# A transformer block on eight cores: the first group's output products and their weights move to earlier heads

## The chip, the cores and the metric

The kernel runs on 8 cores of one Trainium2 chip, each core with a sequence half of its own and no traffic between cores. Time is the device time of the slowest core, in microseconds (us). A core has TensorE (PE, with its weight loads as PEld), VectorE (DVE), ScalarE (ACT), GpSimd (POOL) and SyncE (SP), which issues the DMAs here.

## The reference, cut to what matters

One conditioned transformer block in f32: B = 4 sequences of 1024 tokens, C = 512, 16 heads of 32.

```
mod = silu(c) @ ada_w.T + ada_b             # shift, scale and gate for both halves
h   = layernorm(x) * (1 + scale_msa) + shift_msa
q, k, v = split(h @ qkv_w.T + qkv_b)
a   = softmax(q @ k.T * HD**-0.5, masked) @ v          # 16 heads
x   = x + gate_msa * (a @ proj_w.T + proj_b)
h   = layernorm(x) * (1 + scale_mlp) + shift_mlp
x   = x + gate_mlp * (gelu(h @ fc1_w.T + fc1_b) @ fc2_w.T + fc2_b)
```

## The kernel before

Each core owns 512 of the 1024 tokens of one sequence (QT = 4 tiles of 128) and sees all 1024 keys (TT = 8 tiles). Products that need f32 accuracy from faster passes are made of a high and a low part; others, the output product among them, are plain f32.

After the normalization and the first pieces of q, k and v comes a loop over 16 heads. Heads are counted here as the code counts them, i = 0 to 15, so the change's "heads twelve and thirteen" are i = 11 and 12. Four heads make a group g = 0 to 3. Every engine has its own list of instructions, written out in order, and semaphores between them. In head i:

- TensorE turns the maxima of head i + 1 (`turn_maxima`), then goes through eight key tiles kt = 0 to 7. Each has one `key_scores` product (L1124) into one of two banks. Between them lie the query scores of head i + 2 (`query_scores`, L1109, one per query tile, after kt 0, 1, 2 and 4), the weighing of values (`weigh`, L1137), and what a table of slots (i, kt) adds: pieces of later q and k (heads 0 to 8), denominators and joins of a group (heads 5, 9 and 13), output products (`project`, L1212).
- ScalarE takes the exponential of each key tile (L635). At slots of its own (`EARLY_SLOTS`) it casts the first three MLP weight tiles to their high part (`early_high`, L622).
- VectorE first copies out the turned maxima of head i + 1 (`turn_out`, L807 and L809), then takes the four maxima of head i + 2 (`maximum`, L801), then what the head number adds.
- GpSimd sums the exponentials of each head in three long additions (L469, L472, L475), then, behind head 14, makes the low parts of MLP weights (L461).
- SyncE copies the two rows of maxima for head i + 1 into `q_st` (`load_max_rows`, L313), and issues the other loads at places fixed by the head number. All of its DMAs go to one hardware queue.

Three waits matter. `key_scores(i, 0)` waits for the rows of head i to have landed. `query_scores(i + 2, 1)` writes the bank that the turned maxima stand in, so it waits for `turn_out(i + 1)`. And `turn_out(i + 1)` writes a buffer that the row copies of head i read, so it waits for those to have landed.

The output product is `attn.T @ w_proj`, four parts g by four tiles t into four banks, with w_proj multiplied by the gate beforehand. In the kernel before, the 1 MB load of w_proj is issued by SyncE in head 11, VectorE multiplies all four parts in head 14, nine of the sixteen products lie at slots of heads 14 and 15 and seven behind the last head. x (already with the gated bias, added by GpSimd in heads 6 to 9) is added by an identity product on TensorE for tiles 0 and 1, and by VectorE (`late_residual`, L972) for tiles 2 and 3. Behind the last head, `project(2, LATE_TILES[0])` is issued ahead of the last group's products, which wait for VectorE's last division.

SyncE's order around the change:

```
                if i == 10:
                    sp.wait_ge(piece_full, 3 * G)
                    load_raw(0)
                if i == 11:
                    sp.dma_start(w_proj[:, :, :], wproj).then_inc(wproj_loaded, 16)
                if i == 12:
                    load_raw(1)
```

`load_raw(n)` loads 1 MB of MLP weights. In heads 10 and 11 SyncE also sends the second group's denominators through HBM: it stores them (`den_dram`, L386), waits for the store, loads them as columns (L388), and a head later stores the inverses (`inv_dram`, L392), waits, and loads them spread (L395).

Of the kernel before, what the change touches and what calls it, by code (L numbers as in the profile page):

```python
# [28 lines left out]
P = 128  # L29
# [29 lines left out]
PROJECT_FROM = 14  # L59
TERMS = 3  # L60
KEPT = 2
LATE_TILES = range(QT - 3, QT)
# [5 lines left out]
PROJECT_SLOTS = [(HEADS - 2, kt) for kt in range(3, TT)] + [(HEADS - 1, kt) for kt in (0, 2, 4, 7)]  # L68
EARLY = 3
EARLY_SLOTS = ([(12, 1), (12, 6), (12, 7), (13, 1)], [(14, kt) for kt in range(1, TT, 2)], [(15, kt) for kt in range(1, TT, 2)])  # L70
# [13 lines left out]
def block_kernel(nc, x, cond_t, mask, ada_t, ada, ada_b, wqk, qk_b, wv, v_b, wproj, proj_b, wfc1, fc1_b, wfc2, fc2_b, out):  # L84
# [4 lines left out]
    with ExitStack() as ctx:  # L89
# [155 lines left out]

        wproj_gated, residual_ready, proj_full, x1_ready, last_x1_ready = sem("wproj_gated"), sem("residual_ready"), sem("proj_full"), sem("x1_ready"), sem("last_x1_ready")
# [12 lines left out]
        def _(sp):  # L259
# [89 lines left out]
            for i in range(HEADS):  # L349
# [32 lines left out]
                for g in SPREAD_AT:  # L382
# [6 lines left out]
                    if i == SPREAD_AT[g] + 1:  # L389
# [4 lines left out]
                        for h in range(HG):  # L394
                            sp.dma_start(den_inv[h * HD:(h + 1) * HD, g % 2, :], inv_dram[h:h + 1, :].broadcast_to((HD, OWN))).then_inc(inv_loaded, 16)  # L395
                if i == 10:

                    sp.wait_ge(piece_full, 3 * G)
                    load_raw(0)
                if i == 11:  # L400
                    sp.dma_start(w_proj[:, :, :], wproj).then_inc(wproj_loaded, 16)
                if i == 12:
                    load_raw(1)
# [295 lines left out]
        def _(dve):  # L699
# [192 lines left out]

            def high_weights(n):
# [12 lines left out]
            for i in range(HEADS):  # L906
# [24 lines left out]
                if ahead < HEADS:  # L931
                    for qt in range(1, QT):
                        maximum(ahead, qt)
                        if qt == 1 and filled and filled[1] == 0:
                            queries_split(filled[0])
                if i == MODS_AT:
# [6 lines left out]
                if i == PROJECT_FROM:  # L943

                    dve.wait_ge(wproj_loaded, 16)
                    dve.wait_ge(gates_loaded, 16)
                    for g in range(G):
                        nc.vector.tensor_tensor(w_proj[:, g, :], w_proj[:, g, :], gates[:, 0, :], ALU.mult).then_inc(wproj_gated, 1)
# [19 lines left out]
            def late_residual(t):  # L968

                dve.wait_ge(proj_full, t + 1)  # L970
                dve.wait_ge(residual_ready, t + 1)
# [69 lines left out]
        def _(pe):  # L1041
# [139 lines left out]
            def denominators(g):  # L1181
# [4 lines left out]
                else:  # L1186
                    pe.wait_ge(joined_copied, g)
# [17 lines left out]
            def project(g, t):  # L1205
# [6 lines left out]
                last = nc.tensor.matmul(big_banks[t], attn[:, g, t * P:(t + 1) * P], w_proj[:, g, :], start=g == 0, stop=g == G - 1)  # L1212
# [71 lines left out]

            def add_residual(t):
                pe.wait_ge(residual_ready, t + 1)
# [154 lines left out]
```

## Time and profile before

| | |
|---|---|
| Time, median of 3 runs | 329.98 us (329.72 to 331.68) |
| The profiled execution's own time | 328.08 us |
| Its span, slowest core (core 7) | 326.3 us (all cores 322.8 to 326.3) |
| PE, DVE, ACT, POOL busy | 299.2, 201.7, 156.6, 196.6 us |

The profiled execution is 1.9 us below the median, and 1.8 us of it lie outside the span. Busy time is a mean over stages with different limits; the heads 9 to 15, which the change touches, lie at about 155 to 216 us on core 7.

### The profile page before, as it was taken

What the parts mean: (1) busy time and instruction counts of PE and PEld (TensorE: products, weight loads), DVE (VectorE), ACT (ScalarE), POOL (GpSimd) and SP (SyncE); (2) the same over time, 40 slices, a digit from 0 to 9 for tenths busy, and PEclk for the clock granted to TensorE, in tenths of its full rate; (3) what the DMA queues carried; (4) which work ended last, traced back from release to release, by engine and by line L of the source; (5) the groups of instructions that cost most, each with busy time, mean ns of one, the idle gap of its engine ahead of it and who ended that gap; (6) DMA issues with size and microseconds to landing.
All of it is one profiled execution on the core that took longest, in us unless ns stands there. A gap on an engine that the chain in (4) does not pass through costs nothing.

```text
span 326.3 us, 3964 instructions; the slowest of 8 cores (322.8 to 326.3 us)
## 1 busy us (share of the span) xinstructions
PE 299.2 (92%) x1387; PEld 187.4 (57%) x1387; DVE 201.7 (62%) x276; ACT 156.6 (48%) x282; POOL 196.6 (60%) x117
## 2 busy tenths in 40 slices
PE   2679999779799999899999999999799999999995
PEld 2247887546355544465444433423488888888884
DVE  5559769866878767667766677706627961602523
ACT  1486554226656656655576858643538304114000
POOL 5036099306877769989699989997003993510600
PEclk9999999899999999999999999999999999999999
DMA  6989975102542183016234660035200303000002
GB/s 166 298 304 301 332 168 128 63 4 64 128 109 65 41 228 88 4 36 156 64 75 132 195 225 1 0 109 194 84 3 0 129 5 126 0 1 2 0 32 97
DMA packets 11110, 33.91 MB, mean 104 GB/s; under 512 B 3497, under 2 KB 4033, under 8 KB 8783
## 3 DMA queue, kind: packets, MB, share of 16 engines
q1 hardware_dynamic: 11090, 33.65, 35.0%
q8 instruction: 11, 0.18, 0.2%
q14 instruction: 9, 0.07, 0.1%
HBM read 22.98 MB, written 1.09 MB: 74 GB/s over the span
## 4 chain that ended last, share of the span: by engine, by line
PE 71%; DVE 9%; DMA 8%; SPq 6%; issue 2%; ACT 2%; DVEq 0%
PE s_tile L1361 13%; PE st_bank L1124 8%; PE pv_bank L1137 7%; PE fill_bank L1073 7%; PE s_tile L1109 6%; PE st_bank L1354 5%; DMA wqk_raw<-in_wqk 4%; PE s_tile L1212 4%; PE s_tile L1354 3%; PE s_tile L1091 3%; SPq L285 3%; PE fill_bank L1354 3%; PE pv_bank L1354 3%; PE s_tile L1073 2%; DVE xn L816 2%
## 5 line engine op out<-in xcount | busy, mean ns | idle before, releaser
L635 ACT ACTIVATE probs<-st_bank 128x512 f32<-128x512 f32 x128 | 72.1, 600 | 52.4 <-PE st_bank L1124 51.1
L801 DVE TENSOR_REDUCE neg_max<-s_tile 128x1 f32<-128x1024 f32 x64 | 75.5, 1208 | 6.3 <-PE s_tile L1109 6.3
L461 POOL TENSOR_TENSOR w_lo<-raw,w_hi 128x512 fp32r<-128x512 f32 x32 | 42.8, 1369 | 49.2 <-DVE w_hi L904 49.2
L469 POOL TENSOR_TENSOR sum_p<-probs 128x1024 f32<-128x1024 f32 x15 | 36.2, 2414 | 31.3 <-ACT probs L635 31.2
L1124 PE MATMUL st_bank<-q_st,k_st 99*128 99x512 f32 x128 | 53.8, 463 | 0.8 <-DMA q_st<-max_rows 0.4
L1109 PE MATMUL s_tile<-k_st,q_st 97*128 97x512 f32 x128 | 43.3, 420 | 6.9 <-DVE max_rows L809 3.2
L1124 PEld LDWEIGHTS st_bank<-q_st,k_st 99*128 99x128 f32 x128 | 23.6, 188 | 35.4 <-ACT probs L635 24.4
L475 POOL TENSOR_TENSOR sum_p<-sum_p,probs 128x1024 f32<-128x1024 f32 x15 | 36.8, 2451 | 1.2
L472 POOL TENSOR_TENSOR sum_p<-sum_p,probs 128x1024 f32<-128x1024 f32 x15 | 36.1, 2407 | 1.7 <-ACT probs L635 0.7
L1137 PE MATMUL pv_bank<-probs,v_tok 128*32 128x512 f32 x256 | 34.9, 603 | 0.5
L1109 PEld LDWEIGHTS s_tile<-k_st,q_st 97*128 97x128 f32 x128 | 21.9, 191 | 16.6 <-issue 6.5
L1361 PE MATMUL s_tile<-w_hi,u_lo 128*128 128x512 f32 x64 | 24.9, 389 | 0.0
L1361 PE MATMUL s_tile<-w_hi,u_hi 128*128 128x512 f32 x64 | 24.9, 389 | 0.0
L1361 PE MATMUL s_tile<-w_lo,u_hi 128*128 128x512 f32 x64 | 24.9, 389 | 0.0
L807 DVE CAST max_rows<-s_tile 4x128 fp32r<-4x128 f32 x16 | 4.4, 277 | 28.3 <-PE s_tile L1115 26.2
L904 DVE CAST w_hi<-raw 128x512 fp32r<-128x512 f32 x20 | 21.3, 1128 | 0.0
L695 ACT ACTIVATE u_hi<-st_bank,fc_bias 128x512 fp32r<-128x512 f32 x6 | 4.1, 690 | 29.2 <-PE st_bank L1354 29.2
L438 POOL TENSOR_TENSOR ada_buf<-ada_buf,silu_bc 128x512 f32<-128x512 f32 x8 | 10.5, 1351 | 10.3 <-DVE h_lo L760 10.3
L1212 PE MATMUL s_tile<-w_proj,attn 128*128 128x512 f32 x32 | 15.8, 601 | 0.4 <-DVE attn L959 0.4
L1019 DVE TENSOR_TENSOR u_lo<-st_bank,u_hi 128x512 fp32r<-128x512 f32 x6 | 4.0, 686 | 19.5 <-ACT st_bank L696 19.5
L1073 PE MATMUL fill_bank<-h_hi,wqk_lo 128*128 128x512 f32 x36 | 14.7, 409 | 0.9 <-DVE q_full L772 0.9
L1073 PE MATMUL fill_bank<-h_hi,wqk_hi 128*128 128x512 f32 x36 | 15.4, 427 | 0.0
(230 smaller groups left out, 558.7 us busy)
## 6 DMA issues: line engine op xcount, KB each, us to landing
raw<-in_wfc SPq DMA_DIRECT2D x8, 1024.0 KB, 6.0
k_st<-k_hi SPq DMA_DIRECT2D x32, 128.0 KB, 2.4
ada_buf<-in_ada_t SPq DMA_DIRECT2D x2, 1024.0 KB, 11.6
wqk_raw<-in_wqk SPq DMA_DIRECT2D x4, 512.0 KB, 8.5
ada_buf<-in_ada SPq DMA_DIRECT2D x2, 1024.0 KB, 19.3
q_st<-q_hi SPq DMA_DIRECT2D x32, 64.0 KB, 2.0
k_st<-k_lo SPq DMA_DIRECT2D x16, 128.0 KB, 2.4
x_own<-in_x SPq DMA_DIRECT2D x1, 1024.0 KB, 7.1
```

The costliest lines, as they stand in the source:

```text
L461: nc.gpsimd.tensor_tensor(lo[:, cols], raw[:, cols], hi[:, cols].bitcast(F32), ALU.subtract).then_inc(mlp_lo_ready, 1)
L469: nc.gpsimd.tensor_tensor(even_odd, probs[:, i % 2, 0:2, :], probs[:, i % 2, 2:4, :], ALU.add).then_inc(first_added, 1)
L472: nc.gpsimd.tensor_tensor(even_odd, even_odd, probs[:, i % 2, 4:6, :], ALU.add).then_inc(second_added, 1)
L475: nc.gpsimd.tensor_tensor(even_odd, even_odd, probs[:, i % 2, 6:8, :], ALU.add).then_inc(parts_summed, 1)
L635: nc.scalar.activation(probs[:, i % 2, kt, :], st_bank[kt % 2][:, :], ACT.Exp).then_inc(exp_done, 1)
L801: nc.vector.tensor_reduce(neg_max[:, i, qt:qt + 1], s_tile[qt % 2][:, :], AX_X, ALU.max, negate=True).then_inc(max_ready, 1)
L1073: last = nc.tensor.matmul(piece_place(g, c), w, h, start=n == 0, stop=n == len(products) - 1)
L1109: last = nc.tensor.matmul(s_tile[qt % 2][:, half * N:(half + 1) * N], q_st[buf][0:MAX_ROW, h, qt * P:(qt + 1) * P], k_st[buf][0:MAX_ROW, h ...
L1124: nc.tensor.matmul(st_bank[kt % 2][:, :], k_st[buf][0:ROWS, h, kt * P:(kt + 1) * P], q_st[buf][0:ROWS, h, :], start=True, stop=True).then_ ...
L1137: last = nc.tensor.matmul(pv_bank[j * HD:(j + 1) * HD, :], v_tok[:, kt, i * HD:(i + 1) * HD], probs[:, i % 2, kt, :], start=quad == 0, sto ...
L1354: last = nc.tensor.matmul(bank, w[c % 2][:, j, k, :], h[:, k, :], start=k == 0 and n == 0, stop=k == KT - 1 and n == TERMS - 1)
L1361: last = nc.tensor.matmul(big_banks[t], u[:, c % 2, j, t * P:(t + 1) * P], w[c % 2][:, j, :], start=c == 0 and j == 0 and n == 0, stop=c = ...
```

## The change

TensorE makes the four products of group 0 one by one at slots (11, 2), (11, 5), (12, 2) and (12, 5), each into `fill_bank`; VectorE adds each to x (`add_first_product`), behind the maxima of query tiles 2 and 3. The products left at slots of heads 14 and 15 are six instead of nine, and six instead of seven lie behind the last head. VectorE multiplies one part of w_proj by the gate at the end of each of heads 10 to 13, instead of four in head 14. SyncE loads w_proj in head 9 instead of 11, and raw 1 in head 10, right behind raw 0, instead of 12. ScalarE's casts come some slots earlier. `denominators(2)` and the uses of x wait for the additions.

```
-PROJECT_FROM = 14
+FIRST_GATED = 10
+FIRST_PRODUCTS = {(11, 2): 0, (11, 5): 1, (12, 2): 2, (12, 5): 3}
+FIRST_ADDED = {(11, 2): 0, (11, 3): 1, (12, 2): 2, (12, 3): 3}
-LATE_TILES = range(QT - 3, QT)
+LATE_TILES = range(QT - 2, QT)
-PROJECT_SLOTS = [(HEADS - 2, kt) for kt in range(3, TT)] + [(HEADS - 1, kt) for kt in (0, 2, 4, 7)]
+PROJECT_SLOTS = [(HEADS - 2, kt) for kt in (2, 3, 5, 7)] + [(HEADS - 1, kt) for kt in (2, 4)]
-EARLY_SLOTS = ([(12, 1), (12, 6), (12, 7), (13, 1)], [(14, kt) for kt in range(1, TT, 2)], [(15, kt) for kt in range(1, TT, 2)])
+EARLY_SLOTS = ([(11, 3), (11, 5), (11, 7), (12, 1)], [(12, 6), (12, 7), (13, 1), (13, 2)], [(14, kt) for kt in range(1, TT, 2)])
...
+                if i == 9:
+
+                    sp.wait_ge(piece_full, 3 * G)
+                    sp.dma_start(w_proj[:, :, :], wproj).then_inc(wproj_loaded, 16)
                 if i == 10:
 
-                    sp.wait_ge(piece_full, 3 * G)
                     load_raw(0)
-                if i == 11:
-                    sp.dma_start(w_proj[:, :, :], wproj).then_inc(wproj_loaded, 16)
-                if i == 12:
                     load_raw(1)
...
+            def add_first_product(t):
+
+                dve.wait_ge(first_product_full, t + 1)
+                dve.wait_ge(residual_ready, t + 1)
+                nc.vector.tensor_tensor(x_own[:, t, :], x_own[:, t, :], fill_bank[:, :], ALU.add).then_inc(first_product_added, 1)
...
+                        if (i, qt) in FIRST_ADDED:
+                            add_first_product(FIRST_ADDED[i, qt])
...
-                if i == PROJECT_FROM:
-
+                if FIRST_GATED <= i < FIRST_GATED + G:
+
+                    g = i - FIRST_GATED
                     dve.wait_ge(wproj_loaded, 16)
                     dve.wait_ge(gates_loaded, 16)
-                    for g in range(G):
-                        nc.vector.tensor_tensor(w_proj[:, g, :], w_proj[:, g, :], gates[:, 0, :], ALU.mult).then_inc(wproj_gated, 1)
+                    nc.vector.tensor_tensor(w_proj[:, g, :], w_proj[:, g, :], gates[:, 0, :], ALU.mult).then_inc(wproj_gated, 1)
+                if i == HEADS - 2:
                     invert_late(G - 2)
                     divide(G - 2)
...
-                dve.wait_ge(residual_ready, t + 1)
+                dve.wait_ge(first_product_added, t + 1)
...
-                    pe.wait_ge(joined_copied, g)
+                    pe.wait_ge(first_product_added, QT)
...
-                last = nc.tensor.matmul(big_banks[t], attn[:, g, t * P:(t + 1) * P], w_proj[:, g, :], start=g == 0, stop=g == G - 1)
+                last = nc.tensor.matmul(big_banks[t], attn[:, g, t * P:(t + 1) * P], w_proj[:, g, :], start=g == 1, stop=g == G - 1)
...
+            def first_product(t):
+
+                if t == 0:
+                    pe.wait_ge(wproj_gated, 1)
+                    pe.wait_ge(attn_ready, 1)
+                    pe.wait_ge(joined_copied, 2)
+                else:
+                    pe.wait_ge(first_product_added, t)
+                nc.tensor.matmul(fill_bank[:, :], attn[:, 0, t * P:(t + 1) * P], w_proj[:, 0, :], start=True, stop=True).then_inc(first_product_full, 1)
+
...
-                pe.wait_ge(residual_ready, t + 1)
+                pe.wait_ge(first_product_added, t + 1)
...
-            early = [(g, t) for g in range(G - 1) for t in range(QT) if g < G - 2 or t not in LATE_TILES]
+            early = [(g, t) for g in range(1, G - 1) for t in range(QT) if g < G - 2 or t not in LATE_TILES]
...
+                    if (i, kt) in FIRST_PRODUCTS:
+                        first_product(FIRST_PRODUCTS[i, kt])
```

## Rows read from the trace of the kernel before

**Rows 1.** Window of head 11: us; PE, PEld, DVE, ACT, POOL busy; clock; DMA.

```profile
172.57:179.45 6.88, 6.80 (x35) 2.96 (x33) 5.33 (x7) 4.84 (x9) 6.72 (x4) 1.00 0.55 155
```

**Rows 2.** Timeline of TensorE's weight loads, heads 11 and 12: start, us, line, [idle before].

```profile
172.76 0.19 PEld L1124 LDWEIGHTS st_bank<-q_st,k_st 99*128 99x128 f32 x1
...
173.43 0.36 PEld L1109 LDWEIGHTS s_tile<-k_st,q_st 97*128 97x128 f32 x2
...
179.79 0.19 PEld L1124 LDWEIGHTS st_bank<-q_st,k_st 99*128 99x128 f32 x1
...
183.38 0.19 PEld L1124 LDWEIGHTS st_bank<-q_st,k_st 99*128 99x128 f32 x1 [0.42 <-ACT probs L635]
...
184.09 0.19 PEld L1124 LDWEIGHTS st_bank<-q_st,k_st 99*128 99x128 f32 x1 [0.17 <-ACT probs L635]
184.57 0.19 PEld L1124 LDWEIGHTS st_bank<-q_st,k_st 99*128 99x128 f32 x1 [0.30 <-ACT probs L635]
```

**Rows 3.** Chain that ended last, 160 to 190 us: start, us, what.

```profile
174.88 4.98 DMA inv_dram<-den_cols
...
182.73 4.89 DMA q_st<-max_rows
...
187.66 0.73 PE st_bank L1124 x2
```

**Rows 4.** Timeline of SyncE's DMA issues: start, us to issue, line, what.

```profile
169.40 1.28 SPq L313 DMA_DIRECT2D q_st<-max_rows  x2
170.72 0.51 SPq L386 DMA_DIRECT2D den_dram<-den_inv  x1
172.40 0.34 SPq L388 DMA_DIRECT2D den_cols<-den_dram  x1
172.78 0.43 SPq L347 DMA_DIRECT2D raw<-in_wfc  x1
...
181.64 0.42 SPq L401 DMA_DIRECT2D w_proj<-in_wproj  x1
...
183.76 0.46 SPq L347 DMA_DIRECT2D raw<-in_wfc  x1
```

**Rows 5.** Landing: w_proj on core 7, on core 4, raw 1 on core 7.

```profile
DMA to landing us min/median/max: 6.7/6.7/6.7
...
DMA to landing us min/median/max: 4.9/4.9/4.9
...
DMA to landing us min/median/max: 7.1/7.1/7.1
```

**Rows 6.** Timeline of VectorE: two maxima and a copy-out of head 11, a division.

```profile
169.13 2.41 DVE L801 TENSOR_REDUCE neg_max<-s_tile 128x1 f32<-128x1024 f32 x2 [0.59 <-PE s_tile L1109]
172.72 0.28 DVE L807 CAST max_rows<-s_tile 4x128 fp32r<-4x128 f32 x1 [1.19 <-PE s_tile L1115]
...
189.36 1.21 DVE L891 TENSOR_TENSOR attn<-attn,den_inv 128x512 f32<-128x512 f32 x1
```

**Rows 7.** Timeline of GpSimd: the third sum of head 10, the second of head 12.

```profile
175.56 2.39 POOL L475 TENSOR_TENSOR sum_p<-sum_p,probs 128x1024 f32<-128x1024 f32 x1
...
187.64 2.38 POOL L472 TENSOR_TENSOR sum_p<-sum_p,probs 128x1024 f32<-128x1024 f32 x1
```

**Rows 8.** Chain that ended last, two of the nine output products in heads 14 and 15.

```profile
201.38 0.86 PE s_tile L1212 x2
202.47 0.86 PE s_tile L1212 x2
```

**Rows 9.** Timeline of VectorE behind the last head.

```profile
226.50 0.25 DVE L977 BATCH_NORM_AGGREGATE mean_var<-bn 128x2 f32<-128x6 f32 x2
227.49 0.69 DVE L972 TENSOR_TENSOR x_own<-x_own,s_tile 128x512 f32<-128x512 f32 x1 [0.74 <-PE s_tile L1212]
```

**Rows 10.** Windows about an early pause of TensorE, columns as in Rows 1.

```profile
57.00:61.10 4.10, 1.99 (x11) 1.22 (x9) 3.33 (x6) 2.17 (x6) 2.88 (x3) 1.00 0.00 0
...
62.80:66.20 3.40, 3.40 (x9) 2.34 (x7) 2.56 (x3) 0.00 (x0) 0.00 (x0) 0.50 0.48 155
```

More of the change, by code:

```diff
@@ L244, in block_kernel @@
         blocks_turned, late_cols_inverted, last_attn_ready = sem("blocks_turned"), sem("late_cols_inverted"), sem("last_attn_ready")
+        first_product_full, first_product_added = sem("first_product_full"), sem("first_product_added")
         wproj_gated, residual_ready, proj_full, x1_ready, last_x1_ready = sem("wproj_gated"), sem("residual_ready"), sem("proj_full"), sem("x1_ready"), sem("last_x1_ready")
```

## The prediction, as recorded before the run

> **What bounds the kernel now.** I read the windows of the heads first, then TensorE's weight loads, then the chain that ended last. In the window of head 11 TensorE counts as busy for 6.80 of 6.88 us, VectorE for 5.33, ScalarE for 4.84 and GpSimd for 6.72 [rows 1]. The weight loads show what lies behind TensorE's figure: the key products of a head stop for exponentials, 0.42, 0.17 and 0.30 us in head 12 [rows 2]. So TensorE sets the pace in its order, with some 0.9 us of waits in a head of 7.03 us (first key product at 172.76 in head 11 and at 179.79 in head 12 [rows 2]), and VectorE has 1.5 us to spare. Last comes the chain: between 174.88 and 187.66 us it isn't an engine that ends late but DMAs, the store of inverted denominators (4.98 us) and the copy of the row maxima (4.89 us), which releases the first key product of head 13 at 187.66 [rows 3]. Head 13 was due one head after head 12, at 179.79 + 7.03 = 186.82, so it lost 0.84 us. SyncE's issues show why: w_proj's 1 MB was issued at 181.64, just ahead of that row copy [rows 4], and the copy landed at 182.73 + 4.89 = 187.62, 5.98 us behind w_proj's issue. The same with raw 0: issued at 172.78 [rows 4], and the small store behind it landed at 174.88 + 4.98 = 179.86, 7.08 us later. A small DMA issued behind a 1 MB load waits for most of that load. What has to be asked of this change is therefore which small copies its loads now stand before.
>
> **w_proj in head 9.** SyncE reaches that place behind the last stacked rows, at 169.40, where it now issues the row copy of head 11 [rows 4]. w_proj goes there, the rows behind it land at 169.40 + 5.98 = 175.4, and the first key product of head 11, which ran at 172.76, waits 2.6 us. In the kernel before the rows came with no wait [rows 2].
>
> **The gating in head 10.** It adds a wait on VectorE: behind the maxima, which end at 169.13 + 2.41 = 171.54 [rows 6], VectorE stops until all of w_proj has landed, 6.7 us from its issue on core 7 and 4.9 on core 4 [rows 5], so until 176.1 on core 7. Queued behind it are the copy-out of the maxima (at 172.72 before [rows 6]) and all maxima of head 11; TensorE waits for that copy-out at its second query score (weight load at 173.43 [rows 2]). Then comes GpSimd. A division of the same shape, two inputs in SBUF, began at 189.36 and ended at 190.57 [rows 6]; the sum beside it ended at 187.64 + 2.38 = 190.02 [rows 7]. The division ended 0.55 us behind the sum, so I price a gating at what is left of the sum that runs, plus 0.55. At 176.1 that is the third sum of head 10, which ends at 175.56 + 2.39 = 177.95 [rows 7]: gating to 178.50, copy-out of two times 0.28 and the semaphores to 179.1. The second query score moves from 173.43 to 179.1, **5.7 us**. From the other end, a load as fast as core 4's lands at 174.3, the gating slips in ahead of the third sum (behind the second, so to about 176.1), and the score runs at 176.7: 3.3 us. I take core 7's own landing, since core 7 is the slowest.
>
> The Trainium skill has that lock as a rule (SBUF — State Buffer, "Who interferes with whom"): of a VectorE instruction with two SBUF inputs and a GpSimd instruction that reads SBUF, the second to start is blocked until the first is done. It speaks against the gating at these places, and the division's row agrees; shared bandwidth would have made the gating some tenths longer instead and the wait end with the landing, near 176.9, for a sum about 1.6 us less at that point.
>
> **raw 0 and raw 1 together in head 10.** The denominators' store (170.72 [rows 4]) now stands behind w_proj and lands 7.08 us from its issue, at 176.5; after the column load's 0.34 us raw 0 is issued at 176.9, raw 1 right behind. The rows of head 12 come after both. Two 1 MB loads in a row landed 190.86 and 188.34 us (183.76 + 7.1 and 181.64 + 6.7 [rows 4, 5]), 2.5 us apart, so the rows land at 176.9 + 5.98 + 2.5 = 185.4. Head 12 without that would start at 179.1 + 6.36 (from 173.43 to 179.79 [rows 2]) - 0.4 (a wait on exponentials no longer met) + 1.1 (products, below) = 186.2. So the rows are hidden by 0.8 us; were VectorE's delay the shorter 3.3, they would set the start to 185.4 in its place, and the cast of raw 0, now at (11, 3), would wait for raw 0 as well (176.9 + 6.6 or so = 183.5). The two ways come out within 1 us.
>
> **The products in heads 11 and 12.** One f32 product takes 0.86 us, and two slots with one lie 1.09 us apart [rows 8]. Two in a head are 1.72 us on TensorE; of the 0.89 us of waits [rows 2] they fill about 0.6, since the key products behind still need the exponentials. Net **1.1 us a head, 2.2 in all** (bounds 0.8 and 1.7 a head). VectorE's addition, one input in PSUM as in `late_residual`, is 0.69 us [rows 9]; two and a gating of 0.55 to 1.2 are 1.9 to 2.6 against 1.5 us to spare in the old 6.88 us head, but against 2.6 in one 1.1 us longer. So it is hidden, just; without that cover it is up to 1 us a head.
>
> From head 12's start at 186.3 the next takes 7.03 + 1.1, so head 13 starts at **194.4 against 187.66, +6.8 us**. That contains the 0.84 us back, since raw 1 and w_proj no longer stand before head 13's rows. The gatings of heads 11 to 13 wait behind sums in VectorE's pause ahead of the copy-out (1.19 us [rows 6]); I cost them at nothing beyond it, at most 1.2 us each where a sum has just begun.
>
> **Heads 14 and 15.** Three slots lose their product: three times 0.86 = **-2.6 us** [rows 8], if exponentials keep up (1.09 us a slot leaves them room); -1.3 if half of each turns into such a wait. Casts and gatings leaving there change nothing: TensorE's slots are closed without a wait for them.
>
> **Behind the last head.** Of seven products the first is hidden beneath the wait for the division; six follow before, five now. Tile 2 is full 0.86 us earlier, and VectorE, done with the aggregate at 226.50 + 0.25 = 226.75, adds it then instead of at 227.49: **-0.7 us** [rows 9]; nothing (0) if VectorE or the square root is late, 0.86 at most.
>
> **The clock.** TensorE now does some 0.5 us of work between about 173.1 and 179.1. Near 59 us, a stretch with 1.99 us of work in 4.10 was followed by 3.40 us at a granted clock of 0.50, the lower of the two levels (1.2 GHz), on this core [rows 10]. A fall behind the new pause is likely. Half speed for 3.4 us costs at most 1.7 us, nothing if it falls into the pause; I take **+0.8**.
>
> Sum on core 7: 6.8 - 2.6 - 0.7 + 0.8 = **+4.3 us**: a span of 330.6 and, since the profiled run (328.08) lies 1.9 below the median, a time of 329.98 + 4.3 = 334.3.
>
> **The rivals.**
> 1. Loads as fast as core 4's on every core that counts. Then head 11 loses 3.3 us; raw 0 is issued near 175.1, the rows of head 12 are hidden, and head 12 starts at 176.7 + 6.36 - 0.4 + 1.1 = 183.8, head 13 at 191.9: +4.2, less 3.3, plus 0.8 is +1.7, 331.7. For it: 4.9 us on core 4; against it: the slow cores decide the time. By the Trainium skill's 358 GB/s for transfers from HBM (SBUF — State Buffer, "Summary: rules for kernel authors") and some 2 us of fixed cost (DMA: Bandwidth & Descriptors, "Latency and other measured facts") 1 MB would take an estimated 4.9 us, as on core 4, and not core 7's 6.7.
> 2. Faster: the loads are hidden. It decides when w_proj and the rows behind it land by 172.76, 3.4 us from the issue. Then no wait is left, the products cost 2.2, the 0.84 comes back, heads 14 and 15 and the end give 3.3: -1.9, 328.1; with the products wholly in the waits (0.8 a head) -2.5. No landing here is that short.
> 3. Pile-up: the clock falls for longer, or the casts wait for raw 0 besides VectorE's wait, and later gatings collide with sums: two of these, 1.7 + 1.0 more, 337.
> 4. It doesn't do what it says at the end: the product behind the last head was covered, so its 0.7 stays and the time is 335.0. It changes no sign.
>
> **How the numbers follow.** About 1% (3.3 us) is what a measurement of this kernel can tell from no change. Chances: forecast 0.60 with rival 4 in it, rival 1 0.18, rival 2 0.09, rival 3 0.13. Of the forecast I put three quarters above 333.3, one quarter within; rival 1 is within, rival 3 above; of rival 2 a third passes 326.7. That is slower 0.58, within 1% 0.39, faster 0.03. The range 330.0 to 337.5 holds the forecast, nearly all of rival 1 and most of rival 3.
>
> **What would show it.** In the profile after: first key product of head 11 released by the row copy near 175.4; VectorE's gating in head 10 at rest until w_proj's landing and ending 0.55 us behind a sum; heads 13 to 15 shifted by some 7 us and shorter by 2.6 in all; `late_residual` 0.7 us earlier from the last join; a granted clock of 0.50 near 180. If heads 11 and 12 run at 8 us with no wait on DMAs, the core of this is wrong. What else would break it: rows that overtake the big load, or a w_proj landing within 4 us.

## The result, and the profile after

The changed kernel takes **336.12 us** (median of 3 runs, 333.98 to 336.9) against 329.98: a ratio of 1.0145, 95% interval 1.0091 to 1.02, so slower, by 3 to 6.6 us. The same kernel, timed again on another chip, gave 1.0133 (1.0075 to 1.0191). The forecast was 334.3, +4.3 us. The ratios leave disturbed runs out, so they need not be the quotients of the medians.

The profiled execution took 336.9 us, span 335.1. Its slowest core is core 6, where the prediction worked with core 7 (span 331.1), so rows of both are shown. To place the time I cut every core's span at the first exponential of heads 10 to 14 (i as the code counts), at the last exponential of all, and at the first late addition (`late_residual(2)`). Medians over the 8 cores of each profiled execution, in us:

| | head 10 | 11 | 12 | 13 | 14 and 15 | to the late addition | rest |
|---|---|---|---|---|---|---|---|
| before | 6.87 | 7.05 | 7.25 | 9.90 | 18.30 | 10.74 | 98.78 |
| after | 8.86 | 12.28 | 8.36 | 9.90 | 16.60 | 9.06 | 99.08 |
| difference | +1.99 | +5.23 | +1.11 | 0 | -1.70 | -1.68 | +0.30 |

The sum is +5.25 us: heads 10 and 11 lose 7.2, some 1.1 of it the two products of head 11; the four moved products cost and give about what they were priced at. Up to head 10 nothing differs in the program; its start lies between 163 and 172 us over the cores and kernels profiled here, and that start, with the length of the stall, decides which core is the slowest.

**The stall, step by step.** First the chain that ended last on core 6: start, us, what.

```profile
171.19 6.81 DMA w_proj<-in_wproj
178.03 0.38 DVE w_proj L959
178.40 1.44 issue
179.84 0.28 DVE max_rows L810
180.15 0.29 DVE max_rows L812
180.58 1.19 PE s_tile L1121 x2
```

Where the chain of the kernel before held the denominators' store and a row copy [rows 3], it now holds w_proj's load, the gating (L959) and the copy-out of the maxima (L810, L812), which releases TensorE's second query score (L1121). SyncE's issues on core 6 (start, us to issue, line) show the order that starts it:

```profile
171.19 0.58 SPq L402 DMA_DIRECT2D w_proj<-in_wproj  x1
171.82 1.94 SPq L316 DMA_DIRECT2D q_st<-max_rows  x2
173.81 0.52 SPq L389 DMA_DIRECT2D den_dram<-den_inv  x1
178.55 0.34 SPq L391 DMA_DIRECT2D den_cols<-den_dram  x1
178.93 0.91 SPq L350 DMA_DIRECT2D raw<-in_wfc  x2
180.46 1.48 SPq L316 DMA_DIRECT2D q_st<-max_rows  x2
```

The row copy (L316) now stands behind w_proj; before it went out at once [rows 4]. TensorE's weight loads, core 6, the last column what ended the idle time:

```profile
178.40 0.50 PEld L1136 LDWEIGHTS st_bank<-q_st,k_st 99*128 99x128 f32 x2 [4.16 <-DMA q_st<-max_rows]
180.55 0.50 PEld L1121 LDWEIGHTS s_tile<-k_st,q_st 97*128 97x128 f32 x2 [1.65 <-issue]
```

The first key product of head 11 had no wait before [rows 2]; now 4.16 us end with the row copy, 7.2 us behind the issue of w_proj (1.87 to 4.16 us over the eight cores). Two cores' VectorE and GpSimd show what ends the other wait. Core 6, VectorE, then GpSimd:

```profile
170.64 2.41 DVE L804 TENSOR_REDUCE neg_max<-s_tile 128x1 f32<-128x1024 f32 x2 [0.59 <-PE s_tile L1121]
178.03 1.89 DVE L959 TENSOR_TENSOR w_proj<-w_proj,gates 128x512 f32<-128x512 f32 x1 [4.97 <-DMA w_proj<-in_wproj]
179.84 0.27 DVE L810 CAST max_rows<-s_tile 4x128 fp32r<-4x128 f32 x1
```

```profile
177.03 2.35 POOL L478 TENSOR_TENSOR sum_p<-sum_p,probs 128x1024 f32<-128x1024 f32 x1
```

VectorE waits 4.97 us for the load, then the gating ends at 179.92, 0.54 us behind the sum's end at 177.03 + 2.35 = 179.38. That is the division's pattern [rows 6, 7]. On core 7 the load landed between two sums (VectorE, then GpSimd):

```profile
176.01 0.69 DVE L959 TENSOR_TENSOR w_proj<-w_proj,gates 128x512 f32<-128x512 f32 x1 [3.94 <-DMA w_proj<-in_wproj]
```

```profile
173.63 2.34 POOL L475 TENSOR_TENSOR sum_p<-sum_p,probs 128x1024 f32<-128x1024 f32 x1
176.05 2.87 POOL L478 TENSOR_TENSOR sum_p<-sum_p,probs 128x1024 f32<-128x1024 f32 x1
```

The second sum ended at 175.97, the gating began at 176.01, 0.04 us ahead of the third sum, and took 0.69 us; here the sum was the late one, 2.87 us in place of 2.39 [rows 7], so 0.48 us more, where a full wait for the gating's end would be 0.65. These rows bear out the rule of the Trainium skill that the prediction weighed (SBUF — State Buffer, "Who interferes with whom": the second of the two to start is blocked until the first is done), in both directions.

**The clock.** Core 7's windows through heads 10, 11 (in two) and 12, from its weight loads, then core 6's pause and what followed (columns as in Rows 1):

```profile
166.20:172.60 6.40, 6.32 (x31) 2.61 (x30) 5.23 (x6) 5.12 (x10) 6.32 (x4) 1.00 0.46 101
172.60:177.30 4.70, 2.11 (x10) 0.82 (x6) 1.25 (x4) 1.68 (x3) 4.54 (x3) 0.81 0.59 201
177.30:187.30 10.00, 9.95 (x35) 4.34 (x36) 7.06 (x9) 4.33 (x9) 4.78 (x3) 0.75 0.63 229
187.30:195.65 8.35, 8.35 (x39) 3.87 (x38) 7.40 (x10) 6.39 (x13) 7.40 (x4) 1.00 0.00 0
```

```profile
172.00:176.90 4.90, 2.59 (x14) 0.89 (x13) 1.05 (x1) 2.04 (x4) 4.82 (x3) 1.00 0.60 210
176.90:187.10 10.20, 7.75 (x18) 3.39 (x19) 6.20 (x8) 1.68 (x3) 2.40 (x2) 0.50 0.54 212
```

TensorE, at the full clock through head 10, was at rest for over half of 172.60 to 177.30 on core 7, and the granted clock fell to 0.50, the 1.2 GHz level, as after the early pause [rows 10]. On core 7 a mean of 0.75 over the 10 us behind the pause means 5 us at half clock, with TensorE busy nearly all the time: at most 2.5 us of lost time (the 0.81 ahead of it is another 1.8 us at half clock, most of it at rest). On core 6 the clock stayed at 0.50 for all 10.20 us. Summed over heads 10 to 13, the cores spent 3.4 to 10.2 us at 0.50 (median 6.8), and none in the kernel before. What that costs by itself is read from e11 below.

**What was gained.** TensorE at the end of head 15 and behind it, before on core 7 and after on core 6 (start, us, line, what, count):

```profile
215.61 0.50 PE L1124 MATMUL st_bank<-q_st,k_st 99*128 99x512 f32 x1
215.95 1.02 PE L1212 MATMUL s_tile<-w_proj,attn 128*128 128x512 f32 x2
216.91 1.49 PE L1171 MATMUL st_bank<-sum_p,ones 128*32 128x512 f32 x9
...
223.78 5.39 PE L1212 MATMUL s_tile<-w_proj,attn 128*128 128x512 f32 x12 [0.40 <-DVE attn L959]
```

```profile
225.84 0.50 PE L1136 MATMUL st_bank<-q_st,k_st 99*128 99x512 f32 x1
226.27 1.49 PE L1183 MATMUL st_bank<-sum_p,ones 128*32 128x512 f32 x9
...
233.15 4.53 PE L1224 MATMUL s_tile<-w_proj,attn 128*128 128x512 f32 x10 [0.40 <-DVE attn L971]
```

One product is a pair of instructions. Behind the division there are ten in place of twelve, 4.53 in place of 5.39 us: 0.86. Of the three that left slots of heads 14 and 15, one stood behind the last key product (215.95); so two of the three shorten heads 14 and 15 (-1.70) and two products shorten the way to the late addition (-1.68). Then VectorE gives 0.3 back, the tail of core 6:

```profile
236.04 0.66 DVE L984 TENSOR_TENSOR x_own<-x_own,s_tile 128x512 f32<-128x512 f32 x1
236.81 0.48 DVE L997 SCALAR_TENSOR_TENSOR shift<-mean_var,rstd 128x2 f32<-128x2 f32 x1
```

```profile
235.99 1.27 POOL L491 TENSOR_TENSOR fc_bias<-fc_bias,gates 128x512 f32<-128x512 f32 x1
```

The late addition, 1.68 us nearer to the last exponential now, is followed by a shift (a small VectorE operation with two SBUF inputs), which ends 0.03 us behind GpSimd's gating of a bias (235.99 + 1.27 = 237.26): 0.48 us in place of 0.16 before.

### The profile page after: what moved, and what is told of

Read it like the earlier page. It is cut to its first block, busy times and chain, and to the rows that moved or that the text cites. A ratio compares the mean times of both kernels' runs of the same rounds, so it can differ in the third digit from the quotient of the medians.

```text
span 335.1 us, 3972 instructions; the slowest of 8 cores (327.3 to 335.1 us)
## 1 busy us (share of the span) xinstructions
PE 304.2 (91%) x1387; PEld 190.1 (57%) x1387; DVE 199.7 (60%) x280; ACT 156.7 (47%) x282; POOL 194.7 (58%) x117
## 3 DMA queue, kind: packets, MB, share of 16 engines
HBM read 22.98 MB, written 1.09 MB: 72 GB/s over the span
## 4 chain that ended last, share of the span: by engine, by line
PE 73%; DMA 8%; DVE 8%; SPq 6%; issue 2%; ACT 2%; DVEq 0%
PE s_tile L1385 13%; PE st_bank L1136 8%; PE pv_bank L1149 8%; PE s_tile L1121 7%; PE fill_bank L1085 7%; PE st_bank L1378 5%; SPq L288 4%; DMA wqk_raw<-in_wqk 4%; PE s_tile L1378 3%; PE s_tile L1103 3%; PE fill_bank L1378 2%; PE pv_bank L1378 2%; PE s_tile L1085 2%; PE s_tile L1224 2%; DMA w_proj<-in_wproj 2%
## 5 line engine op out<-in xcount | busy, mean ns | idle before, releaser
L804 DVE TENSOR_REDUCE neg_max<-s_tile 128x1 f32<-128x1024 f32 x64 | 75.9, 1210 | 10.2 <-PE s_tile L1121 10.2
L1136 PE MATMUL st_bank<-q_st,k_st 99*128 99x512 f32 x128 | 55.2, 477 | 4.1 <-DMA q_st<-max_rows 3.7
L1121 PE MATMUL s_tile<-k_st,q_st 97*128 97x512 f32 x128 | 45.1, 435 | 8.1 <-DVE max_rows L812 4.4
L1136 PEld LDWEIGHTS st_bank<-q_st,k_st 99*128 99x128 f32 x128 | 24.3, 193 | 41.6 <-ACT probs L638 24.6
L1149 PE MATMUL pv_bank<-probs,v_tok 128*32 128x512 f32 x256 | 35.7, 618 | 0.3
L1121 PEld LDWEIGHTS s_tile<-k_st,q_st 97*128 97x128 f32 x128 | 23.0, 200 | 18.3 <-issue 8.6
L810 DVE CAST max_rows<-s_tile 4x128 fp32r<-4x128 f32 x16 | 4.4, 277 | 22.6 <-PE s_tile L1127 22.6
L1085 PE MATMUL fill_bank<-h_lo,wqk_hi 128*128 128x512 f32 x36 | 14.8, 411 | 0.0
## 6 DMA issues: line engine op xcount, KB each, us to landing
ada_buf<-in_ada_t SPq DMA_DIRECT2D x2, 1024.0 KB, 11.3
```

The source lines that it names most:

```text
L804: nc.vector.tensor_reduce(neg_max[:, i, qt:qt + 1], s_tile[qt % 2][:, :], AX_X, ALU.max, negate=True).then_inc(max_ready, 1)
L1085: last = nc.tensor.matmul(piece_place(g, c), w, h, start=n == 0, stop=n == len(products) - 1)
L1121: last = nc.tensor.matmul(s_tile[qt % 2][:, half * N:(half + 1) * N], q_st[buf][0:MAX_ROW, h, qt * P:(qt + 1) * P], k_st[buf][0:MAX_ROW, h ...
L1136: nc.tensor.matmul(st_bank[kt % 2][:, :], k_st[buf][0:ROWS, h, kt * P:(kt + 1) * P], q_st[buf][0:ROWS, h, :], start=True, stop=True).then_ ...
L1149: last = nc.tensor.matmul(pv_bank[j * HD:(j + 1) * HD, :], v_tok[:, kt, i * HD:(i + 1) * HD], probs[:, i % 2, kt, :], start=quad == 0, sto ...
```

## The experiments

The theory: two waits on w_proj's load, the rows' of head 11 behind it on the queue and VectorE's gating on its landing, make a pause, and the clock falls behind it. Its rivals: that the moved products and additions cost the time, that the gating loses it to GpSimd alone, or that the loads alone do.

**One load moved (e1_load_in_pause).** The changed kernel with w_proj issued at the start of SyncE's head 9.

```
             for i in range(HEADS):
+                if i == 9:
+                    sp.wait_ge(piece_full, 3 * G)
+                    sp.dma_start(w_proj[:, :, :], wproj).then_inc(wproj_loaded, 16)
                 for g in range(2, G):
...
-                if i == 9:
-
-                    sp.wait_ge(piece_full, 3 * G)
-                    sp.dma_start(w_proj[:, :, :], wproj).then_inc(wproj_loaded, 16)
```

> The changed kernel with one edit: w_proj is loaded at the very start of SyncE's head 9, in a pause of 4.6 us before the stacked queries, instead of right ahead of the rows of head 11. Theory: the loss is the row copy and VectorE's gating waiting for that load, and the clock that falls in the pause. Then no key product waits for rows in head 11, the gating in head 10 waits at most for a sum of GpSimd (under 2.1 us), the clock stays whole in heads 10 to 13, and the time is 5 to 7 us below the changed kernel, 0 to 2 us below the kernel before. Rival: the products, additions and gatings in heads 10 to 13 cost the time themselves; then it stays 3 us or more above the kernel before.

Measured 332.03 us against 330.04, ratio 1.0033 (0.9998 to 1.0067). Head 10 is back at 6.86 us, head 11 at 9.47, and no core but one falls to half clock in these heads. Moving this one load takes back 1.1 of the 1.45%, with all products, additions and gatings in place. So products and additions are not what makes the loss. The run stays short of the expectation, which was 0 to 2 us below the kernel before. One part of what is left is the gating, which still meets a sum (core 0, VectorE, GpSimd, then TensorE's weight load for the second query score of head 11):

```profile
171.78 2.12 DVE L958 TENSOR_TENSOR w_proj<-w_proj,gates 128x512 f32<-128x512 f32 x1
```

```profile
170.95 2.39 POOL L471 TENSOR_TENSOR sum_p<-probs 128x1024 f32<-128x1024 f32 x1
```

```profile
174.51 0.30 PEld L1120 LDWEIGHTS s_tile<-k_st,q_st 97*128 97x128 f32 x2 [0.75 <-issue]
```

It ends at 173.90, 0.56 us behind the sum, and takes 2.12 us for 0.69 of work. Most of that falls into the pause that VectorE has anyway; the copy-out behind it lets the second query score start 0.75 us late, 0.73 to 0.76 on all eight cores. The collision alone costs that much, and doesn't make the loss of 5.2 us in head 11.

**The rows ahead of the load (e2_rows_first).** The changed kernel with w_proj issued in head 10 right behind the rows of head 11.

```
                     load_max_rows(i + 1)
+                if i == 10:
+                    sp.wait_ge(piece_full, 3 * G)
+                    sp.dma_start(w_proj[:, :, :], wproj).then_inc(wproj_loaded, 16)
...
-                if i == 9:
-
-                    sp.wait_ge(piece_full, 3 * G)
-                    sp.dma_start(w_proj[:, :, :], wproj).then_inc(wproj_loaded, 16)
```

> The changed kernel with w_proj loaded right behind the rows of head 11 instead of right ahead of them. Theory: of the two waits on the load VectorE's gating is the one that ends last, since VectorE's queue holds the copy-out of the maxima behind it; so the first key product of head 11 comes on time, the second query score as late as before, and the time is within 1.5 us of the changed kernel. Rival: the row copy is what costs; then the time falls by 2.5 us or more.

Measured 338.67 us, 1.0224 (1.0157 to 1.0291): 2.5 us slower than the changed kernel, where I had expected at most 1.5 either way; the two intervals overlap, but heads 10 and 11 show it too (23.4 against 21.1 us). Head 10 is at 6.86 us, so the rows' wait is gone, and head 11 takes 16.50. VectorE on core 3, then GpSimd:

```profile
178.33 1.95 DVE L958 TENSOR_TENSOR w_proj<-w_proj,gates 128x512 f32<-128x512 f32 x1 [4.94 <-DMA w_proj<-in_wproj]
```

```profile
177.39 2.34 POOL L477 TENSOR_TENSOR sum_p<-sum_p,probs 128x1024 f32<-128x1024 f32 x1
```

The gating's wait is the same as on core 6 of the changed kernel (4.94 and 4.97 us), and it ends 0.55 us behind the sum. So the two waits of the theory aren't added: they lie over each other, and the gating's ends last. Without the rows' wait TensorE's pause isn't shorter, it begins later and comes in one piece: on core 3 the second query score waits 5.61 us, where core 7 of the changed kernel waits 2.08 for the rows and 1.69 for the score. Every core spends 6.8 to 10.2 us at half clock.

**The loads alone (e3_loads_only).** The kernel before with w_proj moved to the end of head 9 and both raw loads to head 10.

```
+                if i == 9:
                     sp.wait_ge(piece_full, 3 * G)
-                    load_raw(0)
-                if i == 11:
                     sp.dma_start(w_proj[:, :, :], wproj).then_inc(wproj_loaded, 16)
-                if i == 12:
+                if i == 10:
+                    load_raw(0)
                     load_raw(1)
```

> The kernel before with the loads alone moved (w_proj in head 9, raw 0 and raw 1 in head 10); products, gating, additions and casts stay. Theory: the rows of head 11 wait 2 to 2.6 us, the rows of head 12, behind two big loads, 1 to 2 us more, 0.8 us comes back in head 13, and the clock may fall: 2.5 to 4.5 us above the kernel before. Rival, that the compute moved into heads 11 and 12 makes the loss: within 1 us of the kernel before.

Measured 335.56 us, 1.0179 (1.0127 to 1.023), above the 2.5 to 4.5 us that I had expected. The loads alone cost as much as the whole change, which also has 3.4 us of gains at the end; by the stages heads 10 to 12 lose 4.4 us here, of the 8.3 that the changed kernel loses there, so about half without any gating or product moved. Weight loads of core 7, heads 11 and 12:

```profile
176.03 0.30 PEld L1124 LDWEIGHTS st_bank<-q_st,k_st 99*128 99x128 f32 x2 [1.96 <-DMA q_st<-max_rows]
...
185.21 0.30 PEld L1124 LDWEIGHTS st_bank<-q_st,k_st 99*128 99x128 f32 x2 [1.69 <-DMA q_st<-max_rows]
```

Both heads wait for rows on this core and on three more (the other four cores wait for over 1 us in one of the two heads): head 11 for those behind w_proj, and head 12 for those behind raw 0 and raw 1, which in the changed kernel are covered by VectorE's delay (no such wait at 187.30 on core 7). Taking the gating away lets the next late transfer show. On five of the eight cores the clock falls to 0.50 as well.

**TensorE kept at work (e4_kept_at_work).** The changed kernel with two idle products ahead of head 11's first key product and two behind the second.

```
+            def fill_time(products):
+                for _ in range(products):
+                    nc.tensor.matmul(fill_bank[:, :], ident[:, :], v_bias[:, :], start=True, stop=True)
...
+                    if i == 11 and kt == 0:
+                        pe.wait_ge(joined_copied, 2)
+                        fill_time(2)
                     key_scores(i, kt)
+                    if i == 11 and kt == 1:
+                        fill_time(2)
```

> The changed kernel with two idle f32 products (0.86 us each) ahead of the first key product of head 11 and two ahead of its second query score, into a bank that is free there; they change no result and no wait. Theory: the fall of the clock behind the pause costs 2 to 4 us by itself; with TensorE at work the clock stays whole or falls for less, and the time is 2 to 3 us below the changed kernel. Rival: the low clock falls into time that TensorE waits in anyway; then the time is the same, or up to 1 us above for the added products.

Measured 336.09 us, 1.0154 (1.0092 to 1.0216): no gain in the run's time, where I had expected 2 to 3 us. Yet the clock did what was asked. The window of about 12 us from 172 on, core 0, columns as in Rows 1: first the changed kernel, then the one with idle products.

```profile
172.00:184.20 12.20, 7.92 (x19) 3.52 (x20) 6.89 (x8) 1.68 (x3) 4.22 (x2) 0.58 0.62 236
```

```profile
172.00:184.00 12.00, 11.81 (x46) 5.24 (x45) 8.93 (x12) 5.71 (x12) 8.37 (x4) 1.00 0.56 214
```

1.00 in place of 0.58, 46 matmuls (8 of them the idle products) in place of 19 in about the same time. No core fell in heads 10 to 13, and heads 10 to 12 sum to 27.98 us in place of 29.50. The profiled execution's slowest core began head 10 late, at 171 us, ahead of anything that the edit touches. So the clock's fall is worth some 1.5 us by the stages (1.0 against e11's 28.94 us for the same heads); the run's time doesn't resolve it. Three cores, that slowest one among them, are at rest for 1.8 to 2.5 us in heads 10 and 11 even so.

**No products (e5_no_products)** and **gains only (e6_gains_only).** e5 is e1 with the four products of group 0 and their additions left out. e6 is the kernel before without group 0's products, with the change's slots and late tiles.

```
-FIRST_PRODUCTS = {(11, 2): 0, (11, 5): 1, (12, 2): 2, (12, 5): 3}
-FIRST_ADDED = {(11, 2): 0, (11, 3): 1, (12, 2): 2, (12, 3): 3}
+FIRST_PRODUCTS = {}
+FIRST_ADDED = {}
```

> The kernel of e1_load_in_pause without the four products of group 0 and their additions (group 0's part of the attention output is left out); loads, gating and casts as there. Theory: two products cost a head 1.1 us of their 1.72, so head 12 falls from 8.35 to 7.25 us, the kernel before's; head 11 keeps the 1 us that the gating at the end of head 10 costs behind a GpSimd sum and falls from 9.4 to about 8.2. Rival: VectorE's additions and gatings fill head 12; then it stays above 8.

```
-LATE_TILES = range(QT - 3, QT)
+LATE_TILES = range(QT - 2, QT)
...
+PROJECT_SLOTS = [(HEADS - 2, kt) for kt in (2, 3, 5, 7)] + [(HEADS - 1, kt) for kt in (2, 4)]
...
+            early = [(g, t) for g in range(1, G - 1) for t in range(QT) if g < G - 2 or t not in LATE_TILES]
```

> The kernel before without group 0's products (its part of the attention output is left out), with the change's slots and last tiles; loads, gating and casts as before. Theory: this is the change's gain alone: heads 14 and 15 fall by 1.7 us and the stretch from the last exponential to the first late addition by 1.7, with heads 10 to 13 as before; the 0.3 us that the changed kernel loses behind that, where a small VectorE instruction stood behind a GpSimd one, come back in part if GpSimd lies otherwise. 3.0 to 3.4 us below the kernel before in all. Rival: the gain needs the gating out of head 14; then heads 14 and 15 fall by less than 1 us.

e5: 335.21 us against 332.51 on its chip, 1.0074 (1.0042 to 1.0106). Head 12 takes 7.02 to 7.06 us on three cores that kept the full clock, against 8.35 with the products in it: 1.3 us for two. Head 11 stayed at 8.5 to 8.7 us on these cores, though, where the second query score waits 0.73 to 0.75 us behind the gating as in e1, and has a median of 11.81; so something else than products held it. On the other five cores it is a load; the chain on core 0 names it:

```profile
174.17 6.44 DMA raw<-in_wfc
180.64 0.03 ACT w_hi L624
181.17 0.59 ACT probs L637
```

ScalarE's cast, at (11, 3) now, waits for raw 0's landing, with the exponentials queued behind it. That is a third wait on a load: 1.64 to 2.18 us on these five cores, 0.16 at most on the three others. The clock fell on just these five; in e1 it fell on the one core where the cast waits 1.90 us (0.68 at most on the rest). How much of that is a later landing, and how much a head that reaches the cast sooner without its products, isn't separated here.

e6: 333.56 us, 1.0038 (1.0003 to 1.0072), where I had looked for a gain. The way to the late addition is 9.06 us as in the changed kernel, but heads 14 and 15 take 20.70, 2.4 more than before. VectorE on core 1 (all four gatings in one group), then TensorE:

```profile
197.75 5.27 DVE L948 TENSOR_TENSOR w_proj<-w_proj,gates 128x512 f32<-128x512 f32 x4
```

```profile
201.93 1.10 PE L1212 MATMUL s_tile<-w_proj,attn 128*128 128x512 f32 x2 [2.23 <-issue]
```

With group 0 gone the slots begin with group 1, at (14, 2), and need a part of w_proj that is still to be gated: TensorE is at rest for 2.23 us. All cores have this rest (2.22 to 2.24 us). On core 1, where the clock stays whole, heads 14 and 15 take 19.06 us; on five cores it falls to 0.50 for 3.4 us and they take 20.7, on two for 6.8 us and they take 22.0. The earlier gating is what the new slots can't do without; no gain of them can be had by leaving the gating where it was.

**Gated in head 9 (e7_gated_in_nine), and one product a head (e8_one_a_head).** e7 is e1 with the first part gated in head 9 and raw 1 back in head 11, behind the rows of head 12. e8 is e7 with the first two products a head apart.

```
-FIRST_GATED = 10
+GATED_AT = {9: 0, 11: 1, 12: 2, 13: 3}
...
                     load_max_rows(i + 1)
+                if i == 11:
+                    load_raw(1)
...
                     load_raw(0)
-                    load_raw(1)
```

> The kernel of e1_load_in_pause with part 0 gated at the end of head 9 instead of 10 and parts 1 to 3 in heads 11 to 13, and raw 1 loaded right behind the rows of head 12. Theory: head 11 loses the wait for the gating and falls from 9.4 to 8.4 us; the time is 0.5 to 1 us below the kernel before. Rival: the rows behind the big loads are what made head 11 longer than head 12 there; then it stays above 9.

```
-FIRST_PRODUCTS = {(11, 2): 0, (11, 5): 1, (12, 2): 2, (12, 5): 3}
-FIRST_ADDED = {(11, 2): 0, (11, 3): 1, (12, 2): 2, (12, 3): 3}
+FIRST_PRODUCTS = {(10, 3): 0, (11, 3): 1, (12, 2): 2, (12, 5): 3}
+FIRST_ADDED = {(10, 2): 0, (11, 2): 1, (12, 2): 2, (12, 3): 3}
```

> The kernel of e7_gated_in_nine with products at (10, 3), (11, 3), (12, 2) and (12, 5), so one in each of heads 10 and 11. Theory: one product in a head fills TensorE's 0.9 us of waits for exponentials and costs the head 0.3 us or less, the second costs nearly its whole 0.86: heads 10 and 11 at 7.2 to 7.4 us, head 12 at 8.35, 1 to 2 us below the kernel before. Rival: each product costs 0.55, half of the two's 1.1; then heads 10 and 11 take 7.4 to 7.6 and the time equals that of e7_gated_in_nine.

e7: 333.57 us, 1.0042 (1.0014 to 1.0069), where I had expected 0.5 to 1 us below the kernel before; head 11 is at 9.87 us. Neither the gating nor the rows hold head 11 here; ScalarE on core 2, the slowest, shows the cast's wait for raw 0 that e5 had shown (0.32 to 2.42 us over the cores):

```profile
180.13 0.63 ACT L625 ACTIVATE w_hi<-raw 128x512 fp32r<-128x512 f32 x1 [2.42 <-DMA raw<-in_wfc]
180.67 0.58 ACT L638 ACTIVATE probs<-st_bank 128x512 f32<-128x512 f32 x1
```

e8: 332.35 us, 1.0016 (0.9988 to 1.0044). Head 10, with one product, goes from 6.87 to 7.46 us: 0.59, half of what two cost. So a first product isn't nearly free, as I had thought; one costs about half of two.

**Casts later (e9_casts_later), and the bias sooner (e10_bias_sooner).** e9 is e7 with the casts some slots later. e10 is e9 with GpSimd's gating of the bias in head 12.

```
-EARLY_SLOTS = ([(11, 3), (11, 5), (11, 7), (12, 1)], [(12, 6), (12, 7), (13, 1), (13, 2)], [(14, kt) for kt in range(1, TT, 2)])
+EARLY_SLOTS = ([(12, 1), (12, 6), (12, 7), (13, 1)], [(13, 2), (13, 3), (14, 1), (14, 3)], [(14, 5), (14, 7), (15, 1), (15, 3)])
```

> The kernel of e7_gated_in_nine with ScalarE's casts later: raw 0 from (12, 1), raw 1 from (13, 2), raw 2 from (14, 5). Theory: what still held head 11 there is the cast at (11, 3), which waits for raw 0 with the exponentials of head 11 behind it; then head 11 takes 8.3 to 8.5 us on every core, the clock stays whole in it, and the time is 0.5 to 1.2 us below the kernel before. Rival: the rows of head 12 behind raw 0 hold it as well; then it stays above 9.

```
+                if i == 12:
+                    nc.gpsimd.tensor_tensor(fc2_bias[:, :], fc2_bias[:, :], gates[:, 1, :], ALU.mult).then_inc(pool_step, 1)
...
-            nc.gpsimd.tensor_tensor(fc2_bias[:, :], fc2_bias[:, :], gates[:, 1, :], ALU.mult).then_inc(pool_step, 1)
```

> The kernel of e9_casts_later with the gating of fc2_bias on GpSimd behind the sums of head 12 instead of behind the casts' low parts. Theory: the 0.3 us that the changed kernel loses behind the last head is a small two-input instruction of VectorE that waits for this one; then the stretch from the first late addition to the end falls by 0.3 us, and the time by as much. Rival: another GpSimd instruction takes its place; then nothing changes.

e9: 330.0 us against 330.02, 0.9998 (0.9963 to 1.0034); e10: 330.91, 0.9986 (0.9942 to 1.0029). Head 11 is at 8.36 us in both, and the clock stays whole in heads 10 to 13 on seven of eight cores in e9 and on all in e10. So the third wait was the cast. On e9's core 5, the exception and the slowest, a fourth late transfer shows, the load of the second group's denominators, for which VectorE waits ahead of a maximum; head 11 takes 11.55 us there:

```profile
176.84 0.25 DVE L872 RECIPROCAL den_cols<-den_cols 128x16 f32<-128x16 f32 x1 [2.22 <-DMA den_cols<-den_dram]
```

What makes that load late there isn't shown. In e9 heads 10 to 13 now take 6.86, 8.36, 8.57 and 10.42 us: +3.14 over before, of which 2.2 to 2.6 are the four products, and 0.5 in head 13, where the later casts now fall; -3.38 comes back. The rest of the span is 99.08 us in the changed kernel, 98.87 in e9 and 98.74 in e10 (before 98.78). The shift shows why: it takes 0.48 us on core 6 of the changed kernel, 0.28 in e9, where GpSimd's gating of the bias begins 0.2 us sooner against the late addition (0.24 ahead of it in place of 0.05), and 0.16 in e10, where that gating is gone from there. So 0.2 of the 0.3 us is back in e9 and the rest in e10; the runs' times don't resolve it.

**The changed kernel again (e11_changed_again)**, on the chip of e9 and e10.

> The changed kernel itself once more, beside the two others on one chip, since chips differ in their clock: 1 to 2 per cent above the kernel before, 1.5 to 2 per cent above e9_casts_later.

335.14 us, 1.0133 (1.0075 to 1.0191); heads 10 to 12 at 8.65, 11.93 and 8.36 us.

This run also gives the clock's price by itself. Heads 10 and 11 on cores 2, 0 and 4, columns as in Rows 1:

```profile
163.83:182.44 18.61, 15.75 (x72) 6.91 (x72) 13.75 (x18) 11.13 (x23) 15.45 (x8) 1.00 0.58 191
```

```profile
163.91:184.06 20.15, 17.29 (x72) 7.41 (x72) 14.30 (x18) 11.12 (x22) 15.47 (x8) 0.92 0.54 177
```

```profile
169.12:190.36 21.24, 18.40 (x72) 7.94 (x72) 14.29 (x18) 11.13 (x22) 15.47 (x8) 0.84 0.52 178
```

The same 72 matmuls and the same time at rest (18.61 - 15.75 = 2.86, then 2.86 and 2.84 us), but no time at 0.50 on core 2, 3.4 us on core 0 and 6.8 on core 4: the first stretch costs 1.54 us, the second 1.09. With the clock whole the two heads still take 18.61 us, against 13.92 in the kernel before, and the two products are some 1.1 of that. So the waits make some 3.6 us of the loss, and the clock 1.5 to 2.6 on top. The seven cores of the run with this rest fall into these three groups within 0.15 us; core 7, at rest for 4.79 us and for 10.2 us at 0.50, takes 23.88.

No version here is faster than the kernel before by more than the interval; e9 and e10 equal it.

## Why the prediction came out where it did, step by step

- **Rows behind w_proj: right.** On core 7 the row copy landed 5.05 us behind the issue of w_proj and the key product waited 2.08 us (forecast 5.98 and 2.6; on core 6 it waited 4.16). e1 takes the load away and head 10 is whole again.
- **The gating in head 10: right in kind, too dear in size.** The 5.7 us for the second query score came from a landing of 6.7 us and a third sum to wait for. On core 7 the load landed in 5.72 us, just ahead of that sum. The score ran at 177.35; from the head's start (first key product of head 10 at 166.25, before at 165.72) that is 3.4 us late, the short end of the bound (3.3). On core 6 the long end held: 13.3 us from the head's start (167.23) to the score (180.55), against 7.7 before on core 7, so 5.6 late.
- **The clock: right in kind, too small.** +0.8, at most 1.7, assumed one stretch of 3.4 us, partly in the pause. One stretch costs 1.54 us in e11, two cost 2.6, and core 7 had two. That these two misses cancel is luck: from the first key product of head 10 to that of head 13 core 7 took 29.40 us (166.25 to 195.65), before 21.94 (165.72 to 187.66): 7.5 lost, where 6.8 + 0.8 had been summed. On core 6, the slowest, heads 10 to 12 took 32.4 us where its own before were 21.2: 11.3 lost. There delay and clock both came out long, and the forecast for these heads falls some 3 us short.
- **The addition itself.** Head 12's start was summed as 186.2 and carried on as 186.3, and 6.74 was rounded to 6.8; exact figures give 6.6, and a forecast of +4.1 in place of +4.3. Nothing turns on it.
- **The rows of head 12: right.** They are hidden in the changed kernel, and set the start of head 12 on five cores of e3, where the delay is taken from VectorE.
- **The products: right.** +1.11 us in head 12; 0.59 for one, 1.1 to 1.3 for two. No weight load of head 12 on core 7 shows a wait that ends with an addition.
- **The cast of raw 0: only half seen.** It stood in the text as an aside of the shorter delay. e5, e7 and e9 show that it is a wait by itself, 1.5 us of head 11 (9.87 in e7, 8.36 in e9, on another chip) once the first two are gone.
- **"0.84 comes back in head 13": right for core 7, small in all.** Only cores 5 and 7 had lost it, the medians of head 13 don't move.
- **Heads 14 and 15 and the end: right in sum.** Forecast -2.6 - 0.7 = -3.3, measured -1.70 - 1.68 = -3.38; one of the slots' three lay behind the last key product, so its 0.86 us moved from the first term to the second.
- **"Casts and gatings leaving there change nothing": the kernel's new slots need them gone.** e6 loses 2.4 us in heads 14 and 15 to gatings left in head 14, 0.8 on the core that kept its clock and up to 3.8 where it fell.
- **Behind the late addition: a miss of 0.3 us.** The earlier addition moved a small VectorE operation under a GpSimd one.

Rival 1 (fast loads) happened in part: on five of the eight cores w_proj landed within 5.0 to 5.7 us, near core 4's 4.9, but two of them had the longer clock fall of rival 3. Rival 2 needed a landing within 3.4 us; none came under 4.

## What to carry to other kernels

Before a big load is moved, list what is issued behind it on its queue and which engine will first wait for its landing: issuing one load at the start of a head in place of its end was worth more here (1.1%) than the work that the change was about. Work moved from the end to the middle costs the middle two thirds to three quarters of what the end gives back (2.2 to 2.6 against 3.4 us), so a single new wait of 2 us makes it a loss. When a wait is taken away, look for the next late transfer beneath it: here the rows, the gating, the cast and on one core the denominators' load lay over each other.

## What the chip showed that I had not expected

- The same pause has different prices: with 2.84 to 2.86 us at rest in heads 10 and 11 the granted clock stayed whole on one core (18.61 us), spent 3.4 us at 0.50 on another (20.15) and 6.8 on a third (21.24). e6 shows the same steps behind 2.2 us at rest: 19.06, 20.7 and 22.0 us.
- Idle products in the pause kept the granted clock at 1.00 (0.58 without them) at no cost to the stage.
- The lock between VectorE and GpSimd reaches operations of a few elements: a 128x2 shift took 0.48 us, 0.16 without a GpSimd operation beside it.
- On the chip of e5 to e8 the granted clock was 0.81 for some 15 to 25 us in each of two stretches, near 30 to 58 and 248 to 281 us, on nearly all cores; no run on another chip shows 0.81 anywhere. The kernel before took 332.51 us there, so these four are to be read by their ratios.
